# One kernel, the stretch after attention rearranged: scatters and zero tails spread, clips on VectorE, six shared units last

## The edit

Of the 8 shared units that came first, 6 stay; 4 are mixed into the second stream, and 6 come last. The first stream's zero tails are issued earlier in the last pass of attention, and the second stream's two in a slot, in slots 20 to 23. The inputs of the first two shared units are loaded in the last pass of attention, into a buffer that takes the place of `ROT`. The logits of batch 13 and the turning of the gates move from between the two parts into the first slots. Scatters go two to a slot (slots 3 to 6 and 11 to 18) or three (from 20). G is clipped on VectorE in all slots. The gathers of a slot wait for that slot's first product. The reciprocal root of the last layer norm takes two batches at once, except the last two. The unit table holds 7 instead of 8 as its greatest entry. The diff, without the renumbering of slots in `drain`, of buffer indices and of semaphores:

```diff
+        self.ROT = sb("ROT", [P, 2, N], F32)
+        self.XTL = self.ROT
+        self.xtl_loaded = [sem(f"xtl_loaded{i}") for i in range(2)]
...
+    def load_turned(self, sp, b):
+        sp.dma_start(self.XTL[:, b % 2, :], self.XTD[b]).then_inc(self.xtl_loaded[b % 2], 16)
...
-    def scatter(self, pool, b, k):
+    def scatter(self, pool, b, k, chunks=range(QC)):
 
         p = b.c // 2
         pool.wait_ge(self.gate_step, p * GATE_STEPS + GATE_STEPS)
         pool.wait_ge(self.xn2_ready, b.done(1, 1))
-        for qc in range(QC):
+        for qc in chunks:
...
+                if t.c == SPAN + 5:
+                    for i in range(4):
+                        sp.wait_ge(scattered[i], SCATTERED[0][i] * 16 * QC * TOPK)
+                    sp.wait_ge(ends.count_kept, 2)
+                    for e in range(NE):
+                        row = sp.value_load(ends.CNTI[0:1, e:e + 1], min_val=ROOM * e, max_val=ROOM * e + SPAN * N)
+                        zero_tail(XG[0][bass.ds(row, TILE), :])
...
+                if t.c == B - 1:
+                    for w in range(2):
+                        sp.wait_ge(part1[w], B)
+                        sp.wait_ge(resid[w], B)
+                    for b in range(2):
+                        sp.wait_ge(ends.xT2_stored[b], 16)
+                        ends.load_turned(sp, b)
...
-                if s == 15 and old.live:
+                if s == 15 and old.live and t.c < B - 1:
                     ends.logits(pe, old, misc_bank("lg"))
...
-            ends.read_logits(dve, Batch(B - 3), misc_bank("lg"))
...
-        nc.vector.tensor_copy(EXPERT[:, units], UNIT[:, 0:UNITS[st]]).then_inc(expert_ready, 1)
+        nc.vector.tensor_scalar(EXPERT[:, units], UNIT[:, 0:UNITS[st]], float(NE - 1), None, ALU.min).then_inc(expert_ready, 1)
...
-        SPLITS = 2
+        SPLIT_AT = (0, 2, 4, 6, 7, 8)
         RANKED = 19
         TABLE_AT = 20
-        FRONT = 8
+        FRONT, MIXED = 6, 4
         PACE = 4
 
         ORDER = [("S", b) for b in range(FRONT)] + [("R", i) for i in range(UNITS[0])]
         shared = iter(range(FRONT, B))
+        EVERY = UNITS[1] // (MIXED + 1)
         for i in range(UNITS[1]):
             ORDER.append(("R", UNITS[0] + i))
-            if i % 3 == 2:
+            if i % EVERY == EVERY - 1 and i // EVERY < MIXED:
                 ORDER.append(("S", next(shared)))
         ORDER += [("S", b) for b in shared]
...
+        GROUPS = [(b, b + 1) for b in range(0, B - 2, 2)] + [(B - 2,), (B - 1,)]
+        GROUP_OF = [next(g for g, group in enumerate(GROUPS) if b in group) for b in range(B)]
+        ROOT_AT = [FINISH[group[-1]] + 2 for group in GROUPS]
+        SCALE_AT = [ROOT_AT[GROUP_OF[b]] + 1 + b - GROUPS[GROUP_OF[b]][0] for b in range(B)]
+        END = max(SCALE_AT) + 3
...
         def wait_clip(eng, p, gl):
-            if pool_clips(p):
-                eng.wait_ge(clip_pool[gl], p + 1)
+            if gl == 0:
+                eng.wait_ge(clip_dve[0], p + 1)
+            elif pool_clips(p):
+                eng.wait_ge(clip_pool, p + 1)
             else:
-                eng.wait_ge(clip_dve[gl], p - LAST[0])
+                eng.wait_ge(clip_dve[1], p - LAST[0])
...
-            def zero_tails():
-                for i in range(4):
-                    sp.wait_ge(scattered[i], SCATTERED[1][i] * 16 * GATHERS)
-                sp.wait_ge(count_ready, 2)
-                for e in range(NE):
-                    row = sp.value_load(ends.CNTI[0:1, e:e + 1], min_val=ROOM * e, max_val=ROOM * e + SPAN * N)
-                    sp.dma_start(XG[1][bass.ds(row, TILE), :].rearrange("(p q) c -> p q c", q=QC),
-                                 ZERO[:].rearrange("p (q c) -> p q c", q=QC)).then_inc(zero_filled, 16)
+            def zero_tail(e):
+                if e == 0:
+                    sp.wait_ge(count_ready, 2)
+                row = sp.value_load(ends.CNTI[0:1, e:e + 1], min_val=ROOM * e, max_val=ROOM * e + SPAN * N)
+                sp.dma_start(XG[1][bass.ds(row, TILE), :].rearrange("(p q) c -> p q c", q=QC),
+                             ZERO[:].rearrange("p (q c) -> p q c", q=QC)).then_inc(zero_filled, 16)
 
             def load_turned(b):
                 if b >= 2:
                     sp.wait_ge(xh_ready, SLOT_S[b - 2] + 1)
                     sp.wait_ge(xl_ready, SLOT_S[b - 2] + 1)
-                if b in (0, B - 2):
+                if b == B - 2:
                     for i in range(2):
-                        sp.wait_ge(ends.xT2_stored[i], 16 * (B // 2 - (b == 0)))
-                sp.dma_start(XTL[:, b % 2, :], XTD[b]).then_inc(xtl_loaded[b % 2], 16)
+                        sp.wait_ge(ends.xT2_stored[i], 16 * (B // 2))
+                if b >= 2:
+                    ends.load_turned(sp, b)
...
-                if p == SLOT_R[UNITS[0]] - 6:
-                    zero_tails()
+                if RANKED < p <= RANKED + 4:
+                    for e in (2 * (p - RANKED) - 2, 2 * (p - RANKED) - 1):
+                        zero_tail(e)
...
+                if p < QC - 1:
+                    if due(p):
+                        pe.wait_ge(cwT_ready, p)
+                    turn_gates(p, psX)
+                if p == 1:
+                    pe.wait_ge(ends.y_ready, B)
+                    ends.logits(pe, Batch(B - 3), psG)
...
-            for g in range(QC - 1):
-                turn_gates(g, psH[g])
...
+                if p < QC - 1:
+                    turned_gates(p, psX)
+                if p == 3:
                     ends.exponentials(act, B // 2 - 2)
...
-                for e in range(SPLITS * p, min(SPLITS * p + SPLITS, NE)):
-                    weights_high(e)
+                if p + 1 < len(SPLIT_AT):
+                    for e in range(SPLIT_AT[p], SPLIT_AT[p + 1]):
+                        weights_high(e)
                 if routed(p + 2):
                     stage(ORDER[p + 2][1])
-                if p - 3 in FINISH:
-                    scale(FINISH.index(p - 3))
+                if p in SCALE_AT:
+                    scale(SCALE_AT.index(p))
...
-            ends.normalise(dve, Batch(B - 1), 3, psG)
             weights_low(0, NE)
             turn(0)
+            ends.normalise(dve, Batch(B - 1), 3, psG)
             for p in range(END):
                 turn(p + 1)
                 if p < ALL:
                     products(p, 0)
-                    if not pool_clips(p):
-                        clip(p, 0)
-                if p - 3 in FINISH:
-                    shift(FINISH.index(p - 3))
+                    clip(p, 0)
...
+            def clip(p):
+                pool.wait_ge(gl_ready, 2 * p + 2)
+                nc.gpsimd.tensor_scalar(L[:, p % 2, :], L[:, p % 2, :], LIMIT, -LIMIT, ALU.min, ALU.max).then_inc(clip_pool, 1)
+
+            def scatters(b, first, n):
+
+                for at in range(first, min(first + n, GATHERS * (1 if b == B - 5 else 2))):
+                    ends.scatter(pool, Batch(b + at // GATHERS), at // QC % TOPK, (at % QC,))
+
+            def drain(p):
+
+                last, other = Batch(B - 1), Batch(B - 2)
+                if p == 0:
+                    ends.rsqrt2(pool, other)
+                    ends.normalise2(pool, other)
+                if p == 2:
+                    ends.rsqrt1(pool, last)
+                    ends.add_normed(pool, last)
+                if p == 5:
+                    ends.gate_scores(pool, B // 2 - 2)
+                if 3 <= p < 7:
+                    scatters(B - 5, 2 * (p - 3), 2)
+                if p == 7:
+                    ends.rsqrt2(pool, last)
+                    ends.normalise2(pool, last)
+                if 11 <= p < 19:
+                    scatters(B - 4, 2 * (p - 11), 2)
+                if p == 16:
+                    ends.gate_scores(pool, B // 2 - 1)
+                if p > RANKED:
+                    scatters(B - 2, 3 * (p - RANKED - 1), 3)
...
+            def rsqrt(g):
+                first, n = GROUPS[g][0], len(GROUPS[g])
+                these = slice(first % 4, first % 4 + n)
+                pool.wait_ge(aggr3, first + n)
+                if due(first + n - 4):
+                    pool.wait_ge(z_ready, first + n - 4)
+                if g:
+                    pool.wait_ge(rstd3, g)
+                nc.gpsimd.tensor_scalar(VE3[:, 0:n], MV3[:, these, :, 1], 1.0, EPS, ALU.mult, ALU.add).then_inc(eps3, 1)
+                pool.wait_ge(eps3, g + 1)
+                nc.gpsimd.tensor_tensor(RS3[:, these], VE3[:, 0:n], HALVES[:, 0:n], ALU.pow).then_inc(rstd3, 1)
+
+            nc.gpsimd.memset(HALVES[:], -0.5).then_inc(half_set, 1)
+            pool.wait_ge(half_set, 1)
             for p in range(END):
                 if routed(p + 2):
                     stage(ORDER[p + 2][1])
                 if pool_clips(p):
-                    clip(p, 0)
-                    clip(p, 1)
+                    clip(p)
                 drain(p)
                 for st in range(STREAMS):
```

(60 more changed lines are left out.)

70 lines of the change are left out of this document (26 added, 44 removed).

## What the kernel has to compute

```python
# x: (16, 512, 128), 16 heads of 8
x = x + _layernorm(_L0_attn_ref(_layernorm(x), ...))        # elu+1, rope, softmax, width-3 conv of v
x = x + _layernorm(_L0_ffn_ref(_layernorm(x), ...))

def swiglu(h):
    g = jnp.minimum(h[..., ::2], LIMIT)
    l = jnp.clip(h[..., 1::2], -LIMIT, LIMIT)
    return g * jax.nn.sigmoid(ALPHA * g) * (l + 1.0)

def _L0_ffn_ref(xt):
    scores = softmax(xt @ gate_w.T)
    idx = top_k(scores + gate_b, 2)                          # weights are the scores at idx
    a = swiglu((xt @ w1[e].T + b1[e]) * (xt @ w3[e].T + b3[e]))   # each expert e
    routed = sum over the two chosen e of score[e] * (a @ w2[e].T + b2[e])
    return routed + swiglu((xt @ sw1.T + sb1) * (xt @ sw3.T + sb3)) @ sw2.T + sb2
```

## Where the time went without the edit

| | |
|---|---|
| time, median of 3 runs | 1323.38 us (1322.66 to 1325.52) |
| the profiled execution, its own time | 1318.48 us |
| its span in the trace | 1316.6 us |
| busy PE, DVE, ACT, POOL | 82%, 80%, 72%, 67% |
| mean granted TensorE clock | 0.937 of full speed |
| mean of a clip on GpSimd, G and L; of a copy of a down matrix there | 748 ns, 634 ns; 424 ns |
| from one unit's down product to the next, slots where nothing waits | 4.1 us |
| TensorE idle from 880 to 930 us, 960 to 990 us | 15.9 us, 7.5 us |

### One profiled run, no edit

How to read it: one execution, slowest core, us unless ns; L and a number is a source line. 1 busy time by engine, 2 the same in 40 slices (tenths; PEclk the granted TensorE clock), 3 DMA queues, 4 the chain that set the end, 5 groups by cost and what they waited for, 6 DMA issues and landing times. The chain is left out here.

```text
span 1316.6 us, 22253 instructions
## 1 busy us (share of the span) xinstructions
PE 1073.2 (82%) x6504; PEld 458.6 (35%) x6504; DVE 1059.1 (80%) x2443; ACT 945.3 (72%) x1752; POOL 887.4 (67%) x1184
## 2 busy tenths in 40 slices
PE   1499999999999999999999998977879789877500
PEld 0122222232322222222322322325668568555300
DVE  1498899999999999999999999816748568888633
ACT  1128888888888888888888888886679678766412
POOL 5445456756687788788788785545575735888475
PEclk9559999999999999999999999998999989999955
DMA  2463342342443433432433422022134344445222
GB/s 68 116 155 105 79 106 68 83 105 63 101 101 84 122 92 91 106 100 79 110 91 83 114 83 67 19 86 77 57 118 130 118 158 147 132 130 146 79 50 76
DMA packets 108984, 128.22 MB, mean 97 GB/s; under 512 B 14224, under 2 KB 81844, under 8 KB 108596
## 3 DMA queue, kind: packets, MB, share of 16 engines
q1 hardware_dynamic: 98848, 105.94, 29.7%
q0 software_dynamic: 8192, 16.79, 4.8%
q10 hardware_dynamic: 1824, 4.06, 0.8%
HBM read 58.85 MB, written 59.51 MB: 90 GB/s over the span
## 5 line engine op out<-in xcount | busy, mean ns | idle before, releaser
L1064 DVE TENSOR_REDUCE MX<-psS 128x1 f32<-128x512 f32 x1024 | 649.9, 679 | 62.6 <-PE psS L744 56.8
L959 ACT ACTIVATE PR<-psST 128x512 f32<-128x512 f32 x986 | 535.5, 599 | 113.2 <-PE psST L732 112.2
L744 PE MATMUL psS<-KS,QS 48*128 48x512 bf16 x1024 | 366.0, 400 | 35.9 <-DMA KS<-scratch_parts 23.6
L732 PE MATMUL psST<-QS,KS 51*128 51x512 bf16 x986 | 336.6, 386 | 37.7 <-ACT PR L959 21.6
L758 PE MATMUL psPV<-PR,V 128*32 128x512 f32 x2048 | 273.2, 605 | 6.8 <-ACT SHARED L873 1.5
L732 PEld LDWEIGHTS psST<-QS,KS 51*128 51x128 bf16 x986 | 78.9, 93 | 389.3 <-ACT PR L959 372.8
L1916 POOL DMA_INDIRECT SHARED<-scratch_y,FROM x128 | 130.3, 1018 | 37.8 <-issue 34.9
L456 POOL DMA_INDIRECT scratch_x<-XN,POSI x128 | 130.4, 1018 | 36.5 <-issue 35.7
L744 PEld LDWEIGHTS psS<-KS,QS 48*128 48x128 bf16 x1024 | 87.6, 93 | 90.5 <-DVE MX L1064 60.9
L1485 PE MATMUL psH<-XH,WS 128*128 128x512 f32 x163 | 72.1, 443 | 4.7 <-DVE XL L1683 4.7
L758 PEld LDWEIGHTS psPV<-PR,V 128*32 128x32 f32 x2048 | 40.8, 108 | 78.8 <-issue 59.8
(11 more groups left out here) (213 smaller groups left out, 1990.7 us busy)
## 6 DMA issues: line engine op xcount, KB each, us to landing
scratch_parts<-PT SPq DMA_DIRECT2D x192, 128.0 KB, 2.4
QS<-scratch_parts SPq DMA_DIRECT2D x64, 192.0 KB, 3.7
KS<-scratch_parts SPq DMA_DIRECT2D x64, 192.0 KB, 4.7
XR<-scratch_x SPq DMA_DIRECT2D x46, 256.0 KB, 2.9
scratch_y<-YR SPq DMA_DIRECT2D x46, 256.0 KB
RES<-EL SPq DMA_DIRECT2D x64, 128.0 KB, 2.0
scratch_x<-ZERO SPq DMA_DIRECT2D x18, 256.0 KB, 2.2
X<-in_x SPq DMA_DIRECT2D x16, 256.0 KB, 5.2
```

What stands on the lines that cost most here:

```text
L732: nc.tensor.matmul(bank(st_banks(t), k)[:], KS[t.par][rows, h // 2, kc * P:(kc + 1) * P], QS[t.par][rows, h // 2, :], start=True, stop=Tru ...
L744: nc.tensor.matmul(bank(psS, k)[:], QS[b.par][rows, h // 2, qc * P:(qc + 1) * P], KS[b.par][rows, h // 2, :], start=True, stop=True).then_ ...
L959: nc.scalar.activation(PR[:, s % 2, j, :], bank(st_banks(t), k)[:], ACT.Exp, scale=SCALE).then_inc(st_exp, 1)
L1064: nc.vector.tensor_reduce(out=MX[:, qc, h:h + 1], in_=bank(psS, k)[:], axis=AX.X, op=ALU.max).then_inc(s_max, 1)
```

## Measured

Change in run time: -2.9%.

The changed kernel takes 1285.5 us (median of 8 runs, 1283.8 to 1286.8) against 1323.3 us (1322.3 to 1325.5): a ratio of 0.971, with a 95% interval of 0.970 to 0.972, 37.8 us less. The profiled execution took 1283.7 us with a span of 1281.8 us, so the two traces differ by 34.8 us. The missing 3 us are a matter of which execution was profiled: that of before ran 4.8 us under its median, that of after 1.8 us.

What follows compares the result with a forecast made beforehand. After attention, TensorE's 4.1 us units, GpSimd's scatters and gathers, and a 79 us tail of gathers were taken to bound the kernel; savings of 13, 7, 5, 15 and 5 us, together 45, gave 1323 - 45 = 1278 us, range 1264 to 1296.

Steps and rivals of the forecast that it cites:

- Scatters and clips: After attention: scatters spread two or three to a slot and one clip off GpSimd win back 13 us of TensorE idle time.
- Zero tails: At 1060 to 1070 us: zero tails issued early and singly remove TensorE's wait for rows and its clock drop, 7 us.
- The boundary: Between 880 and 930 us: earlier turned inputs, gates and zero tails moved away save 5 of 16 us of TensorE idling.
- Paired roots: First stream's gather stage: roots of two batches at once save a 1.05 us operation and its partner five times, 5 us.
- The tail: After the last routed store: last routed unit four slots earlier, so twelve gathers run beside shared units, 15 us.
- the rival: Front slots: 33 more VectorE clips of 0.45 us delay products in full, nothing returns elsewhere: 1338 us; slower 0.03.

Runs made afterwards that it cites:

- the four parts put back: Changed kernel with zero tails together, four scatters to a slot, clip of G on GpSimd and old order of units put back at once: 1313.7 us.

## Afterwards

### Why the prediction was right, and which of its terms were not

The prediction was 1278 us from five savings that sum to 45 us; measured were 1285.5 us, 37.8 us less than before. The direction and the size were right. A slot is named below by the start of its product for the down matmul on VectorE, which runs once a unit; slot 33 lies behind all the work that attention leaves. The prediction's three terms for the part before it sum to 25 us (scatters and clips 13, zero tails 7, the boundary between attention and the experts 5), and in the traces slot 33 starts 24.9 us earlier. The mechanism of the first two was right, but that the sum fits so well is luck: they bring 14.7 and 10.6 us there by themselves, and for the boundary no part is left. The two terms of the gathers (roots in pairs 5, tail 15) were too large: behind slot 33 the traces differ by 9.9 us and not by 20.

**The main cause.** GpSimd and SyncE, which ought to serve TensorE's units from behind, set their pace in two places after attention, and the change ended that. With scatters four to a slot and the clip of G on GpSimd put back, the kernel took 13.1 us more (1298.6 us); with the second stream's zero tails in one block, 8.8 us more (1294.3 us): 21.9 of the 37.8 us. With both and the old order of units put back it took 1313.7 us, 28.2 us more. Slot 33 then started at 1084.6 us, as in the kernel before (1084.7 us), against 1059.8 us in the changed one.

**Scatters and clips: expected 13 us, measured 13.1 us.** The argument was that four scatters, two clips and a copy take GpSimd 7.0 us in a slot that TensorE could do in 4.1 us. Both put back took 13.1 us more, and a slot took 7.17 us, in which GpSimd waited for no other engine. The two are one cause and not two: the bursts alone cost 3.8 us, the clip alone 2.4 us. Part of either disappears in slots 12 to 17, two of which are long in the changed kernel for other reasons (6.5 and 8.2 us): there the bursts alone cost 0.5 us, the clip alone made them 1.3 us shorter, and both cost 4.6 us. Who puts back one part at a time would think both minor. The slot of 8.2 us is the change's own: it does 15 operations of the gates on VectorE in one slot, slot 17, which took 5.2 us before.

**Zero tails: expected 7 us, measured 8.8 us.** In one block again, the kernel took 1294.3 us, with TensorE waiting 9.2 us for one row load. In the kernel before it waited 5.6 us; the put-back block also makes SyncE stand 4.1 us for the last scatters, which had long landed there, so 8.8 us is rather too much for this part. The mechanism was right, but the resource is nearer than "transfers in the way": SyncE takes 8.3 us here to issue eight transfers, and stores and loads of rows stand behind them in the same program. The same is seen in the timeline of SyncE in the kernel before:

```profile
1053.12 0.35 SPq L1386 DMA_DIRECT2D XR<-scratch_x  x1
1054.38 8.37 SPq L1395 DMA_DIRECT2D scratch_x<-ZERO  x8
...
1064.26 0.36 SPq L1386 DMA_DIRECT2D XR<-scratch_x  x1
```

and after the change, two at a time, with loads in between:

```profile
1009.76 0.36 SPq L1407 DMA_DIRECT2D XR<-scratch_x  x1
1010.97 1.45 SPq L1414 DMA_DIRECT2D scratch_x<-ZERO  x2
...
1014.38 0.36 SPq L1407 DMA_DIRECT2D XR<-scratch_x  x1
```

**The boundary: expected 5 us; 6.3 us in the trace at slot 8.** The boundary's own part (inputs loaded early, logits, gates and first zero tails moved) was not put back by itself. With the four parts put back and this one kept, the kernel led the one before by 2.6 us at slot 8 and by 0.1 us at slot 33. So by the traces its own share is at most those 2.6 us in that setting, and it is gone again by slot 33; the rest of the 6.3 us belongs to the four parts, which also act in slots 0 to 8. How firm this is depends on the trace of the kernel before, an execution 4.8 us under its median. The 5 us of this term are not shown by any run.

**Paired roots: expected 5 us; GpSimd saved 5.9 us, and a wait that was not priced kept it from the units.** From the first to the last of the first stream's 80 gathers GpSimd took 120.3 us before and 114.4 us after, 5.9 us less, and four slots take 24.0 us instead of 25.3 us. Roots and their partners account for 3.4 of the 5.9 us (seven single roots, 9.1 us, against three pairs, 5.7 us): the prediction had taken a root of two batches to cost no more than one of a single batch, and it takes 1.68 us against 1.05 us. But slots 33 to 61 took 153.4 us before and 155.1 us after. What stands against the saving is the change's new wait, which holds the gathers of a slot until that slot's first product: without it and with the old order of units these slots took 148.7 us, 4.7 us less than before; with the wait and the old order 151.1 us; without it in the new order 149.4 us. No run took the pairs alone back. Because of the wait GpSimd stands idle for 4.7 us before the first gather, and VectorE then pays for the lag of the queue that it depends on. Its timeline in the changed kernel, in slot 43:

```profile
1107.93 0.43 DVE L1730 TENSOR_SCALAR G<-G 128x512 f32<-128x512 f32 x1
1113.83 0.24 DVE L1797 SCALAR_TENSOR_TENSOR SH<-MV,RS 128x4 f32<-128x4 f32 x1 [5.46 <-POOL RS L1982]
1113.99 0.68 DVE L1739 SCALAR_TENSOR_TENSOR HA<-L,SG 128x512 f32<-128x512 f32 x1
```

VectorE's 0.24 us operation for the last layer norm waits 5.5 us for GpSimd's root, and the unit's own product stands behind it. The page "Perfetto Trace Analysis" of the Trainium skill, in "Tensor Engine Instruction (MATMUL, LD_WEIGHTS)", says that ACT, DVE and GPSIMD "are strict FIFO"; the trace agrees, with these 5.46 us.

**The tail: expected 15 us, and this is the step that failed.** The prediction said that the last routed unit moves four slots forward, so twelve gathers run beside shared units. From slot 61 to the end the traces do differ by 11.6 us (78.5 and 67.0 us). But this is not what the order is worth: with the old order alone put back, the kernel took 1287.3 us, 1.8 us more. What ate the gain is the hold on the gathers, a line of the change that the prediction did not price at all. The last routed rows were sent to memory at 1189.4 us, but the first gather of them started at 1201.1 us, released by slot 59's product of G, after 15.8 us in which GpSimd did nothing. With the hold taken out, gathers started at 1189.8 us and the kernel took 1274.8 us; with hold and new order both out, 1284.0 us. So the order is worth 9.2 us by itself, and 1.8 us with the hold (4.5 us in the traces). Even without the hold the term of 15 us was too large. The first of the last 48 gathers then did start 15.9 us earlier than with the old order (1189.8 against 1205.6 us), as the prediction had it, but the last started only 9.8 us earlier (1257.4 against 1267.3 us). In the new order the root of batches 8 and 9 stands behind the fourth of these gathers, 4.4 us from that gather's end to the fifth (1.6 us of it idle, until VectorE's moments were ready), and in the old order ahead of the first; and gathers beside the last shared units took up to 1.5 us, where most others took 0.95 us.

**The clips on VectorE: the rival, not seen.** The way to a slower kernel was that 33 more clips of 0.45 us delay the products (there are 35 more, 62 against 27). With the clip back on GpSimd in slots 0 to 32 the kernel was slower by 2.4 us, not quicker: VectorE had the room.

**What remains.** With the four parts put back, the kernel still took 10.5 us less than the one before measured beside it (1313.7 against 1324.2 us; 5.0 us in the traces). In the traces these are not in the front, but 2 us in slots 33 to 61 and 3 us from there to the end, where roots in pairs and the hold are the differences left. The other 5.5 us cannot be placed, as the traced execution of before ran 4.8 us under its median: they may belong to the boundary. This was not taken apart by a run.

### What to carry to other kernels

Work of a helper engine is cheap as long as that engine catches up before the next burst, so price it by slot and by queue, all tasks together: two parts that cost 3.8 and 2.4 us alone cost 13.1 us together. Look at what a helper's queue issues as well as at what it computes: here eight 256 KB transfers in a row held up the engine that issues them for 8.3 us. A wait that keeps a queue in step with the others must not be the last thing to release work whose data are ready: here one such wait kept a gain of 9.2 us down to 1.8 us, and it shows in the trace as idle time that ends with an engine that has no data for the operation.

### What the runs showed of the hardware that was not expected

TensorE's granted clock fell for stretches in which TensorE was on average 84% busy, and no cost in time shows. Windows in the changed kernel, then in the one with the old order of units:

```profile
1130.00:1150.00 20.00, 16.86 (x77) 12.88 (x76) 18.07 (x48) 14.70 (x27) 16.41 (x20) 0.83 0.51 147
1150.00:1170.00 20.00, 16.78 (x82) 13.26 (x81) 18.10 (x53) 14.88 (x27) 16.27 (x19) 0.83 0.50 148
```

```profile
1130.00:1150.00 20.00, 15.96 (x88) 12.42 (x87) 18.09 (x50) 14.15 (x25) 16.14 (x18) 1.00 0.42 123
1150.00:1170.00 20.00, 14.85 (x75) 10.75 (x73) 18.13 (x49) 13.35 (x24) 16.27 (x19) 1.00 0.53 164
```

A mean of 0.83 is a third of the time at 1.2 GHz and the rest at 2.4 GHz. In finer windows of the changed kernel TensorE was busy 2.0 of 4 us from 1132 to 1136 us, and 2.0 of 4 us from 1156 to 1160 us, at the full clock both times, and in the 8 us behind each the mean clock was 0.57. In the kernel with the old order it stayed at the full clock, with TensorE busy 16.0 and 14.9 of 20 us. Yet four slots take 24.1 us in the first (slot 46 to 50) and 24.0 us in the second. GpSimd is busy 16.1 to 16.4 of 20 us in both, with the issue of the next gather in nearly all that is left, and sets the pace. Over ten executions of the changed kernel the mean clock was 0.932 to 0.938 or 0.958 to 0.965, and those of the lower clock were not the slower ones (1282.8 to 1285.3 us against 1285.0 to 1286.8 us).

The cost of a root on GpSimd grows with its elements: 1.05 us for 4 a partition, 1.68 us for 8. Pairing saves about 0.4 us of the operation itself, and as much again with its partner and the issue of both.
